# A gated delta-rule layer on one core: the first query product, its attention and two exponentials placed ahead of the block merges, and the third projection of the next pass made in four pieces

**Trace summary.** One profiled execution on the slowest core, in us unless ns is written; L12 is line 12 of the kernel. 1 busy time (PEld: TensorE's weight loads), 2 busy tenths in 40 slices (PEclk: granted clock), 3 DMA queues, 4 the chain that ended last, 5 costly groups with the idle time before them and its releaser, 6 DMA issues. The chain is left out here.

```text
span 3656.4 us, 64619 instructions
## 1 busy us (share of the span) xinstructions
PE 3404.0 (93%) x20082; PEld 2110.8 (58%) x20112; DVE 2281.6 (62%) x4048; ACT 1820.4 (50%) x4856; POOL 1540.2 (42%) x2972
## 2 busy tenths in 40 slices
PE   5799999999999999999999999999999999688997
PEld 4365556566656666555555565555666655455554
DVE  2466565655666666565666556666666556378987
ACT  2345544555555555444544444544444455366664
POOL 0344444444444444444444444444444444112221
PEclk9899999999999999999999999999999999799998
DMA  3322112221211222222222222222222211230000
GB/s 115 130 64 62 47 59 63 64 56 66 79 55 58 63 64 64 64 75 87 63 64 63 64 63 64 75 87 63 64 63 64 62 47 35 68 102 9 9 11 15
DMA packets 120660, 227.88 MB, mean 62 GB/s; under 512 B 56512, under 2 KB 58688, under 8 KB 106176
## 3 DMA queue, kind: packets, MB, share of 16 engines
q1 hardware_dynamic: 120384, 224.15, 20.4%
HBM read 206.28 MB, written 17.84 MB: 61 GB/s over the span
## 5 line engine op out<-in xcount | busy, mean ns | idle before, releaser
L542 PE MATMUL A<-xt,wqkv_sb 128*128 128x512 f32 x2048 | 968.7, 615 | 12.6 <-DMA cw<-in_convw 9.9
L1051 DVE SCALAR_TENSOR_TENSOR cv<-A,cw,cv 128x511 f32<-128x511 f32 (+2 forms) x768 | 573.7, 747 | 391.3 <-ACT cv L822 373.2
L1303 POOL TENSOR_TENSOR E<-E,br 128x512 f32<-128x512 f32 x128 | 129.3, 1041 | 1243.0 <-DVE br L1081 1213.7
L542 PEld LDWEIGHTS A<-xt,wqkv_sb 128*128 128x128 f32 x2048 | 396.1, 199 | 429.1 <-issue 417.2
L587 PE MATMUL A<-wz_sb,xt 128*128 128x512 f32 x1024 | 468.9, 596 | 10.5 <-issue 10.2
L612 PE MATMUL A<-wout_sb,yT 128*128 128x512 f32 x1024 | 463.8, 595 | 11.1 <-ACT yT L893 11.1
L1323 POOL TENSOR_TENSOR Xs<-Xs,Xd 128x126 f32<-128x126 f32 (+22 forms) x992 | 391.6, 395 | 77.7
L1320 POOL TENSOR_TENSOR Xd<-As,Xs 128x126 f32<-128x126 f32 (+22 forms) x992 | 375.4, 378 | 76.7 <-DVE As L1117 6.3
L836 ACT ACTIVATE th<-cv 128x512 f32<-128x512 f32 x256 | 160.8, 628 | 387.8 <-DVE cv L1051 387.8
L587 PEld LDWEIGHTS A<-wz_sb,xt 128*128 128x128 f32 x1024 | 189.2, 191 | 218.2 <-issue 216.6
L612 PEld LDWEIGHTS A<-wout_sb,yT 128*128 128x128 f32 x1024 | 187.0, 190 | 204.0 <-issue 184.3
(11 more groups left out here) (187 smaller groups left out, 6309.3 us busy)
## 6 DMA issues: line engine op xcount, KB each, us to landing
wqkv_sb<-in_wqkv SPq DMA_DIRECT2D x64, 1024.0 KB, 7.2
since<-rows_scratch SPq DMA_DIRECT2D x128, 256.0 KB, 7.7
wz_sb<-in_wz SPq DMA_DIRECT2D x32, 1024.0 KB, 8.0
wout_sb<-in_wout SPq DMA_DIRECT2D x32, 1024.0 KB, 6.9
wn<-in_wffn SPq DMA_DIRECT2D x32, 320.0 KB, 3.3
a_x<-in_x SPq DMA_DIRECT2D x4, 1024.0 KB, 5.3
xT_scratch<-xts SPq DMA_DIRECT2D x4, 1024.0 KB, 3.9
xt<-xT_scratch SPq DMA_DIRECT2D x4, 1024.0 KB, 5.0
```

The costliest lines, as they stand in the source:

```text
L542: last = pe.matmul(slot(kind, m)[:, :], wqkv_sb[:, k, n * P:(n + 1) * P], xt[:, k, :], start=(k == 0), stop=(k == HC - 1))
L1051: ins = dve.scalar_tensor_tensor(o, slot(kind, m)[:, 0:T - j], cw[:, par, n, TAPS - 1 - j:TAPS - j], o, ALU.mult, ALU.add)
```

**Old kernel.**

| what | value |
|---|---|
| median of 3 runs | 3656.02 us (3652.63 to 3665.39) |
| profiled execution | 3658.25 us, span 3656.4 us |
| TensorE matmuls (PE) busy | 3404.0 us, 93% of the span |
| VectorE (DVE) busy | 2281.6 us, 62% |
| ScalarE (ACT) busy | 1820.4 us, 50% |
| GpSimd (POOL) busy | 1540.2 us, 42% |
| mean granted TensorE clock | 0.949 |
| DMA | 227.88 MB, mean 62 GB/s |

**Computes.**

```python
def reference(x, ctx, ...):                    # x, ctx: 4 x 512 x 512, f32
    x = x + gated_delta(layernorm(x))          # the change acts here
    x = x + cross_attention(layernorm(x), ctx, ctx)     # 8 heads
    x = x + quantised_ffn(layernorm(x))        # 512 -> 2048 -> 512

def gated_delta(x):                            # 16 key heads, 32 value heads, 128 wide
    conv = silu(causal_conv4(x @ W_qkv.T))     # 4 taps for each channel
    q, k, v = split(conv); q, k = l2norm(q), l2norm(k)
    beta = sigmoid(x @ W_b.T)
    decay = exp(-exp(A_log) * softplus(x @ W_a.T + dt_bias))
    for t in range(512):
        state = state * decay[t]
        delta = (v[t] - k[t] @ state) * beta[t]
        state = state + outer(k[t], delta)
        o[t] = q[t] @ state
    y = o * silu(x @ W_z.T)
    y = y * rsqrt(mean(y * y) + 1e-6) * norm_w
    return y @ W_out.T
```

**Change tried.** In each pass the first query product and its attention come ahead of the third value's transposes and the query sums, and VectorE makes the bound of the next pass's first two chunks right behind that attention. ScalarE computes the first two exponentials of the next pass before and after the SiLU of the eighth projection, and the last two later, behind the first and second copies into the upper half of `Xm`. So its taps of the next pass's first and second projection have fewer exponentials ahead of them. TensorE moves the fourth value's transposes ahead of the second projection of the next pass, and makes the third projection in four pieces instead of two. VectorE reads the fourth value before the second convolution. The units `qk` get semaphores of their own (group `query`), since they are no longer in step with the others. Before the passes, the gate rows are loaded ahead of the tap weights, and the norm weights behind them; both engines wait for the norm weights later. In the stage before the passes two semaphores are merged into a third.

```diff
...
@@ -271,8 +270,8 @@
 
 
 BODY = [("z", 1, "av"), ("pv", 0, "av"), ("pv", 1, "av"), ("z", 2, "av"), ("pv", 2, "av"), ("tv", 0, "v"),
-        ("z", 3, "av"), ("tv", 1, "v"), ("pv", 3, "av"), ("tv", 2, "v"), ("qn", 0, "v"), ("qk", 0, "v"), ("qk", 1, "v"),
-        ("pk", 0, "av"), ("pk", 1, "av"), ("tv", 3, "v"), ("tk", 0, "v"), ("tk", 1, "v"),
+        ("z", 3, "av"), ("tv", 1, "v"), ("pv", 3, "av"), ("qk", 0, "v"), ("tv", 2, "v"), ("qn", 0, "v"), ("qk", 1, "v"),
+        ("pk", 0, "av"), ("tv", 3, "v"), ("pk", 1, "av"), ("tk", 0, "v"), ("tk", 1, "v"),
         ("pk", 2, "av"), ("kk", 0, "v"), ("kk", 1, "v"), ("pk", 3, "av"),
         ("yT", 0, "a"), ("out", 0, "v"), ("yT", 1, "a"), ("zf", 0, "av"), ("yT", 2, "a"), ("out", 1, "v"), ("out", 2, "v"),
         ("yT", 3, "a"), ("wq", 0, "a"), ("out", 3, "v")]
...
@@ -280,8 +279,9 @@
 OUTSIDE = {"qn": 2, "wq": 0}
 BANK = [OUTSIDE[k] if k in OUTSIDE else sum(r not in OUTSIDE for r, _, _ in BODY[:u]) % 5 for u, (k, _, _) in enumerate(BODY)]
 PLACE = {(k, n): u for u, (k, n, _) in enumerate(BODY)}
-GROUP = {"pk": "next", "tk": "next", "kk": "pair", "zf": "next"}
-UNITS = {g: [u for u in BODY if GROUP.get(u[0], "this") == g] for g in ("next", "pair", "this")}
+GROUP = {"pk": "next", "tk": "next", "kk": "pair", "zf": "next", "qk": "query"}
+UNITS = {g: [u for u in BODY if GROUP.get(u[0], "this") == g] for g in ("next", "pair", "this", "query")}
+CREDITED = ("this", "query")
 UNIT = {(k, n): i for units in UNITS.values() for i, (k, n, _) in enumerate(units)}
 
 
...
@@ -406,9 +406,9 @@
                 return
             prev, bodies = held[0]
             which = group(BODY[prev][0])
-            turn = it - bodies + int(which != "this") - int(kind in NEXT)
+            turn = it - bodies + int(which not in CREDITED) - int(kind in NEXT)
             for r in BODY[prev][2]:
-                done = freed(r, *BODY[prev][:2]) + (freed_in_all(r, which) if which == "this" else 0)
+                done = freed(r, *BODY[prev][:2]) + (freed_in_all(r, which) if which in CREDITED else 0)
                 pe.wait_ge(sem(which + "_free_" + r), turn * freed_in_all(r, which) + done)
 
         def full(kind):
...
@@ -471,6 +471,9 @@
                     rows_of_gates(i)
                     passed(i - 1, "pk", 3)
                 sp.dma_start(columns(0, 2 * KG), from_columns(g, 0, 2 * KG)).then_inc(sem("wk_in"), 16)
+                if i == 0:
+                    rows_of_gates(0)
+                    sp.dma_start(nw[:, :], normw).then_inc(sem("norm_in"), 16)
                 if b > 0 and g == 0:
                     passed(i - 1, "pv", HG - 1)
                     sp.dma_start(xt[:, :, :].rearrange("p a n -> p (a n)"), xT_dram[b]).then_inc(sem("xt_in"), 16)
...
@@ -479,16 +482,12 @@
                 if g == 0:
                     sp.wait_ge(sem("xt_in"), 16 * (b + 1))
                 sp.dma_start(cw[:, i % 2, :, :].rearrange("p a n -> p (a n)"), convw[g]).then_inc(sem("cw_in"), 16)
-                if i == 0:
-                    rows_of_gates(0)
                 if i > 0:
                     passed(i - 1, "pv", HG - 1)
                 sp.dma_start(columns(2 * KG, QKV), from_columns(g, 2 * KG, QKV)).then_inc(sem("wv_in"), 16)
                 if i > 0:
                     passed(i - 1, "z", NC - 1)
                 sp.dma_start(wz_sb[:, :, :].rearrange("p a n -> p (a n)"), wz[g]).then_inc(sem("wz_in"), 16)
-                if i == 0:
-                    sp.dma_start(nw[:, :], normw).then_inc(sem("norm_in"), 16)
                 if i > 0:
                     passed(i - 1, "out", NC - 1)
                 sp.dma_start(wn[:, :], wffn[i]).then_inc(sem("wn_in"), 16)
...
@@ -737,36 +736,38 @@
                 gate_z(it, 3)
                 to_tokens(it, par, "tv", 1)
                 projection(it, 7, every)
+                products(it, par, "qk", 0)
                 to_tokens(it, par, "tv", 2)
                 lower_32(it)
                 sums(it)
-                products(it, par, "qk", 0)
                 products(it, par, "qk", 1)
                 merge_32(it)
                 if not last:
                     projection(nxt, 0, every)
                 level_64(it, 0)
+                to_tokens(it, par, "tv", 3)
                 if not last:
                     projection(nxt, 1, every)
                 level_64(it, 1)
-                to_tokens(it, par, "tv", 3)
                 if not last:
                     to_tokens(nxt, par2, "tk", 0)
+                    projection(nxt, 2, (0,))
                 level_64(it, 2)
+                if not last:
+                    projection(nxt, 2, (1,))
 
                 at(pe, "X64", it, 2, 1)
                 was_read(pe, "v", it, "tv", HG - 1)
                 solve(it, 0)
                 if not last:
                     to_tokens(nxt, par2, "tk", 1)
-                if not last:
-                    projection(nxt, 2, front)
+                    projection(nxt, 2, (2,))
                 at(pe, "X64", it, 2, 2)
                 state_update(it, par, 0)
-                if not last:
-                    projection(nxt, 2, back)
                 was_read(pe, "v", it, "qk", 1)
                 within(it, 0)
+                if not last:
+                    projection(nxt, 2, (3,))
                 from_state(it, par, 1, 0)
                 if not last:
                     products(nxt, par2, "kk", 0)
...
@@ -915,7 +916,6 @@
 
             act.activation(junk[:, 0, 0:1], con[:, 0:1], ACT.Copy)\
                 .then_inc(free("a", "z"), freed_in_all("a", "this"))
-            act.wait_ge(sem("norm"), 1)
             last_tap(0, 0, 0, True)
             tanh_of_sum(0, 0, True)
             last_tap(0, 0, 1, True)
...
@@ -930,6 +930,7 @@
             last_tap(0, 0, 3, True)
             tanh_of_sum(0, 3, True)
             tanh_of_z(0, 0)
+            act.wait_ge(sem("norm"), 1)
 
             def body(it, par, last):
                 nxt, par2 = it + 1, 1 - par
...
@@ -954,7 +955,11 @@
                         ins = act.activation(Yc[o:o + 32, pair(c2), :, 0:32], levels[o:o + 32, pair(c2), :, 0:32],
                                              ACT.Copy, scale=-1.0)
                     ins.then_inc(sem("Y32"), 1)
+                if not last:
+                    exponential(nxt, par2, 0)
                 tanh_of_sum(it, 7)
+                if not last:
+                    exponential(nxt, par2, 1)
                 for c2 in range(2):
                     at(act, "T32_full", it, 2, c2 + 1)
                     act.activation(blocks(T64, c2)[32:64, :, :, 0:32], levels[32:64, pair(c2), :, 0:32], ACT.Copy)
...
@@ -967,17 +972,13 @@
                     ins = act.activation(diagonal(Xm, i), Xd[i * BLK:(i + 1) * BLK, :, :], ACT.Copy)
                 ins.then_inc(sem("Xm"), 1)
                 if not last:
-                    for c in range(2):
-                        exponential(nxt, par2, c)
                     last_tap(nxt, par2, 0)
                 at(act, "Xm", it, 1, 1)
                 at(act, "Y64_full", it, 2, 1)
                 act.activation(Yc[64:128, pair(0), :, :], levels[64:128, pair(0), :, :], ACT.Copy, scale=-1.0)\
                     .then_inc(sem("Y64"), 1)
                 if not last:
-                    exponential(nxt, par2, 2)
                     tanh_of_sum(nxt, 0)
-                    exponential(nxt, par2, 3)
                     last_tap(nxt, par2, 1)
                 at(act, "Y64_full", it, 2, 2)
                 act.activation(Yc[64:128, pair(1), :, :], levels[64:128, pair(1), :, :], ACT.Copy, scale=-1.0)\
...
@@ -986,11 +987,14 @@
                 act.activation(Xm[0:64, pair(0), :, 64:128], levels[0:64, pair(0), :, :], ACT.Copy)\
                     .then_inc(sem("X64"), 1)
                 if not last:
+                    exponential(nxt, par2, 2)
                     tanh_of_sum(nxt, 1)
-                    squares_of_keys(nxt, par2, 0)
                 at(act, "X64_full", it, 2, 2)
                 act.activation(Xm[0:64, pair(1), :, 64:128], levels[0:64, pair(1), :, :], ACT.Copy)\
                     .then_inc(sem("X64"), 1)
+                if not last:
+                    exponential(nxt, par2, 3)
+                    squares_of_keys(nxt, par2, 0)
 
                 solved(it, 0)
                 if not last:
...
@@ -1029,12 +1033,11 @@
             dve.memset(Xm[:, :, :, :], 0.0).then_inc(sem("blank"), 1)
             dve.memset(half[:, :], 0.5).then_inc(sem("blank"), 1)
             dve.memset(mhalf[:, :], -0.5).then_inc(sem("blank"), 1)
-            spare = sb("b_spare", [P, len(CREDIT) + 1])
+            spare = sb("b_spare", [P, len(CREDIT) + 2])
             for i, (name, credit) in enumerate(CREDIT.items()):
                 dve.memset(spare[:, i:i + 1], 0.0).then_inc(sem(name), credit)
-            dve.memset(spare[:, len(CREDIT):], 0.0).then_inc(free("v", "z"), freed_in_all("v", "this"))
-            dve.wait_ge(sem("norm_in"), 16)
```

(37 more changed lines are left out.)

**After the run.** New time over old: 0.9756, so faster.

The kernel after takes 3568.83 us (median; 3567.34 to 3570.55), the kernel before 3657.66 us in the same comparison: a ratio of 0.9756, 95% interval 0.9737 to 0.9774. The second half of the level copy starts at 188.0 us in the first pass and at 3038.2 us in the last, so a pass takes 91.9 us where it took 94.7. In the profiled executions the span fell by 90.8 us, and 31 passes account for 86.5 of them.

A forecast was written before the change was run, and what follows sets the result against it. The prediction took TensorE, 93% busy, to bound the kernel where the change acts. From 3656 us it took 70 (waits), 7 (start) and 28 (clock) and added 12 (new wait): 3563 us, with 3525 to 3608 holding it 8 times in 10.

The forecast's parts named there:

- the order of ScalarE's and VectorE's work: Last merges of recurring passes: all three TensorE waits, 81.4 us together, 2.6 us a pass, come from order.
- about 2 us earlier: Moving the first query attention, one bound and two exponentials into idle gaps brings tap, SiLU and level copy about 2 us earlier.
- Waits removed: In the last merges, 70 of the 81 us of TensorE's waits for level copy, first key's SiLU and fourth value go.
- New waits: One quarter left between the second key's transposes and the state update: a wait of 0.4 us a pass, 12 us in all.
- the query guard: VectorE gives it late, the next first projection waits for its bank: 0.6 us a pass, about 3675 us; slower 0.08.
- The start: Before the passes: with the norm-weight wait gone, the first bound starts when the gate rows land, about 7 us earlier.
- The clock: TensorE's 0.50 clock after the waits gives back 0.9 us a pass, 28 us; falls in the small merges stay.

**Why the prediction was right in the total and wrong in its parts.**

**The main cause.** Before, TensorE waited about 2.6 us a pass at the 64-row levels, in three places close together, and behind them its clock fell to 0.50 for 140 us in all. The change breaks that cluster up: of these waits 0.7 us is left of 81.4, and of the 140 us nothing. In the trace TensorE is then idle 52.6 us less and, for the same matmuls, busy 38.2 us less; together 90.8 us of span. With the whole reordering of the passes undone, and only the start and the semaphores as changed, the kernel took 3661.9 us, a ratio of 1.0005, with the three waits and 150 us of late falls back. Every variant in which the late falls went to 0 took 3567 to 3580 us. The one that kept 109 us of them (only the fourth value's transposes and reading made earlier) took 3630.0 us.

**The total and the side were right.** Forecast 3563 us, range 3525 to 3608; measured 3568.8 us. TensorE's waits and clock were the right place to look: the passes got 2.8 us shorter, and no other engine took over. That the total came within 6 us is in part luck: the terms below missed by 7 to 28 us each, and about 11 us of idle time that went elsewhere was in no term.

**The named cause of the waits, the order of ScalarE's and VectorE's work, was not what had to change.** The prediction said that the waits come from attention, bound and exponentials standing ahead of the tap and the level copy, and that the pieces only fill what is left. With all four exponentials back at their old places and the rest as changed, the kernel took 3570.4 us. With attention and bound back as well, and only TensorE's stream and VectorE's reading of the fourth value as changed, it took 3567.1 us; with TensorE's first query product back too, 3573.5 us. The other half alone, in which the product, attention, bound and exponentials move and the level merges stay as before, took 3570.2 us. Either half takes 2.5% off (ratios 0.9748 and 0.9754), both together 2.4% (0.9756): the prediction treated the second as filler for the first, and it is as good a cure alone. What cures in the half with the product was not taken apart: the product moves on TensorE, the rest on the other two engines.

**The step of "about 2 us earlier" was too large.** The prediction had tap, SiLU and level copy come 2 us earlier. Counted from the start of the next pass's first projection, the first key's SiLU ended at 11.3 us before and at 10.6 us after (means of 30 passes of the traces), so 0.7 us earlier. The wait also went because TensorE itself comes later to that SiLU, at 12.1 us where it would have come at 10.6 us without its wait: the projection in between runs at half clock for longer. With attention, bound and exponentials back and TensorE as changed, the SiLU ended at 11.1 us and TensorE came at 11.9, so that 1.6 us of waits were left in all. From the start of the projection to the first 64-row level it took 4.1 us before and 5.9 us after. The pass of the timelines above, before and after:

```profile
1315.52 3.69 PE L542 MATMUL A<-xt,wqkv_sb 128*128 128x512 f32 x8
...
1281.86 6.00 PE L541 MATMUL A<-xt,wqkv_sb 128*128 128x512 f32 x8 [0.18 <-DVE qeps L1114]
```

**Waits removed: 70 us forecast, 80.7 us measured** (81.4 to 0.7). A size, and not a large miss.

**New waits: 12 us forecast, about 40 us measured.** The wait for the state update's operand was foreseen at 0.4 us a pass and came at 0.52, 17.4 us in all (1.7 us of it was there before). Not foreseen were 4.5 us for the query guard, which the prediction gave only as the way to a slower kernel, and 20.4 us of stalls with no releaser ahead of the 32-row merge (1.0 us before).

**The start: 7 us forecast, about 0 measured.** The wait for the norm weights went, and VectorE's first bound started at 103.03 us instead of 108.54. But the gate rows now stand ahead of the tap weights, and TensorE's first projection waits for those. It started at 103.40 us instead of 98.07, and the first convolution at 110.59 us instead of 110.82. The timelines of the start, VectorE and TensorE, in the kernel after:

```profile
103.03 2.36 DVE L1072 TENSOR_TENSOR E<-since,cur 128x1024 f32<-128x1024 f32 x2 [9.07 <-DMA since<-rows_scratch]
110.59 2.32 DVE L1054 SCALAR_TENSOR_TENSOR cv<-A,cw,cv 128x511 f32<-128x511 f32 x3 [5.19 <-ACT cv L823]
...
103.40 9.86 PE L541 MATMUL A<-xt,wqkv_sb 128*128 128x512 f32 x16 [14.29 <-DMA cw<-in_convw]
```

The step read a wait as a gain without asking what the engine would wait for next: the forecast moved the first bound, and the path ran through the projection.

**The clock: 28 us forecast, 38 us measured, by another route.** The prediction let some of the late falls go and the falls in the small merges stay. All late falls went (140 us at half clock to 0, worth 70 us), and the falls in the merges grew (157 to 222 us, a cost of 33 us). With the pieces and the earlier fourth value alone, the whole low clock was 197 us; adding only the early query product brought it to 303 us. So it is that product, taken from between the sums and the merge, that lengthens the fall: it leaves fewer full-width matmuls between `lower_32` and `merge_32`. It cost no time (3573.5 to 3567.1 us), since the half-clock projection fills most of what was a wait of 44.1 us for the SiLU (TensorE 40.5 us busier and 42.4 us less idle).

The Trainium skill (TensorE: Matmul & The Clock Gate, Part 1) has the clock as a gate with two levels that follows how busy TensorE has been. By that rule the trace agrees in its records, which hold only 0.50 and 1.00, and in the late falls, which come behind stretches where TensorE was half idle (0.66 of 2 us busy from 1326 to 1328 us before). The falls in the merges do not show in the busy time: the profile has TensorE busy 2.00 of 2.00 us from 1278 to 1280 us after, with small or narrow matmuls, and the clock is at 0.50 from 1280 us on.

**What stays open.** In two pairs of kernels that differ only in whether the third projection comes in halves or in quarters, the quarters took the late falls away: from 150 to 0 us with the fourth value late, and from 109 to 0 us with it early. In the second pair 45.0 us of SiLU waits beside 34.1 us of copy waits kept them, and 44.1 beside 10.0 did not. Whether the shorter waits or the matmuls put between them decide, and at which spacing, was not tried. Nor was the early query product tried alone with everything else undone.

The stall ahead of the 32-row merge is open too. In the kernel after it came in 12 of 31 passes, at 0.99 to 1.92 us: in every second pass but the last of a sequence. The five kernels with the early query product have 13.3 to 20.4 us of it, the others at most 2.4 us. Two loads of 1 MB each land just then:

```profile
1371.00:1372.00 1.00, 1.00 (x73) 0.88 (x74) 1.00 (x2) 0.43 (x1) 0.00 (x0) 0.95 1.08 451
1372.00:1373.00 1.00, 0.34 (x19) 0.21 (x11) 0.90 (x4) 1.00 (x5) 0.00 (x0) 0.50 0.47 180
1373.00:1374.00 1.00, 0.00 (x0) 0.00 (x0) 0.97 (x5) 0.96 (x4) 0.00 (x0) 0.50 0.04 16
```

The loads alone do not make it: in the pass before this one the same two also end during the merge (1280 to 1282 us, 225 GB/s), without a stall. A late supply of instructions would look like this, as the loop's two passes have their own code. The Trainium skill (Runtime: NRT & Kernel Launch, Instruction fetch mechanics) has each engine's instructions brought in by DMA, block by block, while it runs. The trace points that way: its DMA records have blocks of 16 KB in an instruction queue. In each of the 12 stalled passes one of them started between 0.2 us before and 0.6 us after the first matmul of the merge and took about 1 us, and the stall ended 1.2 to 1.6 us behind it; in none of the other passes did a block start in that time. Whose instructions they were the records do not say, and no run moved them, so this is not shown as the cause, nor is it whether the loads delayed them.

**What to carry to other kernels.**

When several short waits stand close together on the bounding engine, price the cluster once: its idle time plus what the clock loses behind it. Then ask which single edit breaks it up, because two edits that each do so will not add; here either took 2.5% off, and both together 2.4%. Full-width matmuls put between small ones did double duty here: in quarters, the third projection took the wait for the level copy from 33.4 to 7.0 us and the late half clock from 150 to 0. Taking one away from among the small merges can have a price of its own (106 us more of half clock, here hidden behind a wait). Once TensorE's own order was changed, moving the work of the engines that it had waited for brought nothing more (3567.1 us without those moves, 3568.8 with them). And before a removed wait is counted as a gain, follow the path to the next thing that the waiting chain needs, as at the start, where 5.5 us earlier on VectorE brought 0.2 us.

**What the runs showed of the hardware that was not expected.**

- A gain can be nearly all clock. With only the third projection in quarters and the fourth value earlier, TensorE's idle time fell by 9.0 us and its busy time, for the same matmuls, by 71.4 us.
- One projection in quarters instead of halves, with a quarter (0.9 us) on either side of the third level step, took 150 us of late half clock to 0 and the kernel from 3661.9 to 3580.4 us, while 27.7 us of waits for the SiLU stayed.
- A fall of the clock can be free: 106 us more at 0.50 left the time at 3567.1 us beside 3573.5, because a wait for another engine absorbed most of it.
- TensorE stalled for up to 2 us with no releaser in the trace, in alternate passes, where a 16 KB block of an instruction queue started within about 0.6 us of the first matmul of the 32-row merge. In a pass with the same 2 MB of loads and no such block at that time there was no stall.
